# The exponential for the decay rates behind the first copies of the weights, and the first blocks' steps in another order (Mamba-2 and FFN sandwich)

## What was changed

Only the lists in `FIRST` change; no step is added or removed, and the work of each step is the same. On ScalarE `rates:0` (its table load, its wait for all six small loads, the exponential) goes behind `wi_split:0`, the copies of the convolution's and the rates' columns of `in_proj`; `wi_z:0`, the copy of the other 512 columns, goes behind the second piece's codes. On VectorE `rates:0` goes behind `wo_lo:0`. The weights' steps (`dq`, `scale`, `dl`) of all engines are placed anew among those of block 0, and some steps of block 1 change places with their neighbours.

```diff
--- before.py
+++ after.py
@@ -104,46 +104,46 @@
     "pe": """
         xt:1 ip:3 z:3 z:4 ip:4 ip:5 cs:1 z:5 ct:1 seg:4 seg:5 seg:6 gb:1 seg:7 yo:2 xtr:2 st:2 xt:0> yd:2 yt:2
         xtr:3 out:2 yo:3 yd:3 st:3 yt:3 out:3 z:0> z:1> ip:0> ip:1> x1t:1 ip:2> z:2> cs:0> gu:0 ct:0> seg:0>
-        seg:1> seg:2> gu:1 dn:0 gb:0> xtr:0> gu:2 gu:3 yo:0> seg:3> yd:0> st:0> dn:1 dn:2 yt:0> xtr:1> gu:4 gu:5
-        dn:3 yo:1> out:0> yd:1> xt:1> gu:6 dn:4 st:1> yt:1> gu:7 dn:5 gu:8 dn:6 ip:3> out:1> z:3> z:4> dn:7 gu:9
-        dn:8 ip:4> gu:10 ip:5> z:5> cs:1> ct:1> gu:11 seg:4> seg:5> seg:6> seg:7> dn:9 dn:10 gb:1> yo:2> xtr:2>
+        seg:1> seg:2> gu:1 gb:0> xtr:0> dn:0 gu:2 gu:3 yo:0> seg:3> yd:0> st:0> dn:1 dn:2 yt:0> xtr:1> gu:4 gu:5
+        dn:3 yo:1> out:0> yd:1> xt:1> gu:6 dn:4 st:1> yt:1> gu:7 dn:5 gu:8 dn:6 ip:3> out:1> z:3> z:4> dn:7 dn:8
+        gu:9 ip:4> gu:10 ip:5> z:5> cs:1> ct:1> seg:4> gu:11 seg:5> seg:6> seg:7> dn:9 dn:10 gb:1> yo:2> xtr:2>
         gu:12 gu:13 xt:0>> yd:2> st:2> dn:11 yt:2> gu:14 xtr:3> out:2> yo:3> dn:12 yd:3> gu:15 x1t:0> yt:3>
-        dn:13 st:3> out:3> z:0>> z:1>> dn:14 ip:0>> ip:1>> dn:15 x1t:1> ip:2>> z:2>>""",
+        dn:13 st:3> out:3> z:0>> z:1>> dn:14 ip:0>> ip:1>> z:2>> x1t:1> dn:15 ip:2>>""",
     "act": """
-        rates:0 wi_split:0 wi_z:0 dq:0 wo_split:0 xn_split:1 dq:1 dl:0 dq:2 dq:3 dl:1 dq:4 dl:2 taps:3 dl:3 dq:5
-        dt_bias:1 gate:3 gate:4 taps:4 dl:4 taps:5 gate:5 silu:3 silu:4 dq:6 dq:7 dq:8 silu:5 decay_sums:4
-        decay_matrix:4 exps:1 dl:5 decay_sums:5 decay_matrix:5 decay_sums:6 decay_matrix:6 decay_sums:7
-        decay_matrix:7 dl:6 gb_copy:1 dq:9 dq:10 xn_split:0> square:2 yt_split:2 dl:7 dq:11 dl:8 yt_split:3
-        square:3 dl:9 dl:10 dl:11 gate:0> gate:1> taps:0> dt_bias:0> x1_split:1 taps:1> taps:2> gate:2> gelu:0
-        silu:0> silu:1> silu:2> exps:0> split:0 decay_sums:0> decay_matrix:0> decay_sums:1> decay_matrix:1>
-        gelu:1 split:1 gelu:2 gb_copy:0> split:2 decay_sums:2> decay_matrix:2> decay_sums:3> decay_matrix:3>
-        gelu:3 square:0> split:3 yt_split:0> gelu:4 split:4 gelu:5 split:5 xn_split:1> gelu:6 yt_split:1>
-        square:1> split:6 gelu:7 split:7 gelu:8 split:8 taps:3> dt_bias:1> gate:3> gate:4> gelu:9 taps:4>
-        gelu:10 silu:3> taps:5> silu:4> split:9 split:10 gate:5> silu:5> decay_sums:4> exps:1> decay_matrix:4>
-        decay_sums:5> decay_matrix:5> decay_sums:6> decay_matrix:6> decay_sums:7> decay_matrix:7> gelu:11
-        gelu:12 split:11 gb_copy:1> split:12 xn_split:0>> gelu:13 square:2> yt_split:2> split:13 gelu:14 gelu:15
-        split:14 x1_split:0> yt_split:3> split:15 square:3> dt_bias:0>> gate:0>> taps:0>> gate:1>> x1_split:1>
+        wi_split:0 rates:0 dq:0 wo_split:0 dq:1 wi_z:0 dq:2 xn_split:1 dl:0 dq:3 dl:1 dq:4 dq:5 dl:2 taps:3 dl:3
+        dl:4 dt_bias:1 gate:3 gate:4 taps:4 dq:6 dq:7 dq:8 dq:9 dl:5 taps:5 gate:5 silu:3 silu:4 silu:5
+        decay_sums:4 exps:1 decay_matrix:4 decay_sums:5 decay_matrix:5 decay_sums:6 decay_matrix:6 decay_sums:7
+        decay_matrix:7 dl:6 dq:10 gb_copy:1 dq:11 xn_split:0> square:2 yt_split:2 dl:7 dl:8 yt_split:3 square:3
+        dl:9 dl:10 dl:11 gate:0> gate:1> taps:0> dt_bias:0> x1_split:1 taps:1> taps:2> gate:2> silu:0> gelu:0
+        silu:1> silu:2> exps:0> split:0 decay_sums:0> decay_matrix:0> decay_sums:1> decay_matrix:1> gelu:1
+        split:1 gelu:2 gb_copy:0> split:2 decay_sums:2> decay_matrix:2> decay_sums:3> decay_matrix:3> gelu:3
+        square:0> split:3 yt_split:0> gelu:4 split:4 gelu:5 split:5 xn_split:1> gelu:6 yt_split:1> square:1>
+        split:6 gelu:7 split:7 gelu:8 split:8 taps:3> dt_bias:1> gate:3> gate:4> gelu:9 gelu:10 taps:4> split:9
+        silu:3> taps:5> silu:4> split:10 gate:5> silu:5> decay_sums:4> decay_matrix:4> decay_sums:5>
+        decay_matrix:5> decay_sums:6> decay_matrix:6> decay_sums:7> exps:1> decay_matrix:7> gelu:11 gelu:12
+        split:11 gb_copy:1> xn_split:0>> split:12 gelu:13 square:2> yt_split:2> split:13 gelu:14 gelu:15
+        split:14 yt_split:3> square:3> x1_split:0> dt_bias:0>> split:15 gate:0>> gate:1>> taps:0>> x1_split:1>
         taps:1>> taps:2>>""",
     "dve": """
-        stats1:1 xn:1 rates:0 wi_split:0 wo_split:0 dq:0 scale:0 wo_lo:0 dq:1 dl:0 stats1:0> scale:1 xn:0> dq:2
-        xn_split:1 scale:2 dl:1 dq:3 dq:4 scale:3 scale:4 dt_bias:1 conv:3 softplus:1 conv:4 decays:1 conv:5
-        sums:1 dq:5 dl:4 scale:5 dq:6 dq:7 dq:8 dl:5 scale:6 gb_copy:1 dl:3 xdt:2 yoff:2 decayed_products:2
-        decayed_products:3 ydiag:2 state:2 xn_split:0> scale:7 dl:6 xdt:3 yt_split:2 scale:8 dl:2 dq:9 dq:10
-        yoff:3 stats2:2 ydiag:3 ln2:2 scale:9 yt_split:3 dq:11 scale:10 state:3 stats2:3 scale:11 dt_bias:0>
-        ln2:3 x1n:2 dl:7 x1n:3 conv:0> softplus:0> x1_split:1 conv:1> decays:0> conv:2> sums:0> dl:10 inter:0
-        dl:11 dl:8 gb_copy:0> inter:1 decayed_products:0> inter:2 xdt:0> yoff:0> ydiag:0> state:0> inter:3
-        stats1:1> xdt:1> yt_split:0> xn:1> inter:4 decayed_products:1> inter:5 yoff:1> stats2:0> ydiag:1> ln2:0>
-        yt_split:1> inter:6 state:1> xn_split:1> inter:7 dl:9 inter:8 stats2:1> dt_bias:1> ln2:1> conv:3>
-        softplus:1> inter:9 inter:10 conv:4> decays:1> conv:5> sums:1> stats1:0>> gb_copy:1> xn:0>>
-        decayed_products:2> decayed_products:3> inter:11 xdt:2> inter:12 yoff:2> xn_split:0>> ydiag:2> inter:13
-        state:2> x1n:0> x1n:1> yt_split:2> inter:14 xdt:3> yoff:3> stats2:2> ydiag:3> ln2:2> yt_split:3>
-        state:3> inter:15 stats2:3> dt_bias:0>> ln2:3> x1n:2> x1_split:0> x1n:3> conv:0>> x1_split:1> fin:0
-        softplus:0>> ln4:0""",
+        stats1:1 xn:1 wi_split:0 wo_split:0 dq:0 wo_lo:0 rates:0 dq:1 stats1:0> scale:0 scale:1 xn:0> dq:2
+        xn_split:1 scale:2 dq:3 dq:4 scale:3 scale:4 dq:5 dt_bias:1 dl:4 scale:5 conv:3 softplus:1 conv:4
+        decays:1 conv:5 sums:1 dl:5 dq:6 dq:7 dq:8 dq:9 dl:3 gb_copy:1 scale:6 decayed_products:2 xdt:2 yoff:2
+        decayed_products:3 dl:1 dl:2 ydiag:2 state:2 xn_split:0> scale:7 dq:10 xdt:3 yt_split:2 scale:8 dl:0
+        scale:9 dq:11 yoff:3 stats2:2 ydiag:3 ln2:2 dl:7 yt_split:3 state:3 scale:10 stats2:3 scale:11
+        dt_bias:0> ln2:3 dl:6 x1n:2 x1n:3 conv:0> x1_split:1 softplus:0> conv:1> decays:0> conv:2> sums:0> dl:10
+        inter:0 dl:8 dl:11 gb_copy:0> inter:1 decayed_products:0> inter:2 xdt:0> yoff:0> ydiag:0> state:0>
+        inter:3 stats1:1> xdt:1> yt_split:0> xn:1> inter:4 decayed_products:1> inter:5 yoff:1> stats2:0>
+        ydiag:1> ln2:0> yt_split:1> inter:6 state:1> xn_split:1> inter:7 dl:9 inter:8 stats2:1> dt_bias:1>
+        ln2:1> conv:3> inter:9 softplus:1> conv:4> decays:1> inter:10 conv:5> sums:1> stats1:0>> gb_copy:1>
+        decayed_products:2> xn:0>> decayed_products:3> inter:11 xdt:2> inter:12 yoff:2> xn_split:0>> ydiag:2>
+        state:2> inter:13 x1n:0> x1n:1> yt_split:2> inter:14 xdt:3> yoff:3> stats2:2> ydiag:3> ln2:2>
+        yt_split:3> state:3> inter:15 x1n:2> x1_split:0> stats2:3> dt_bias:0>> ln2:3> softplus:0>> x1n:3>
+        conv:0>> x1_split:1> fin:0 ln4:0""",
     "pool": """
         stats1:1 wi_split:0 stats1:0> xdt:2 yoff:2 xdt:3 yoff:3 stats2:2 ln2:2 stats2:3 ln2:3 split:0 split:1
-        xdt:0> split:2 yoff:0> split:3 stats1:1> xdt:1> split:4 yoff:1> split:5 stats2:0> ln2:0> split:6 split:7
-        split:8 stats2:1> stats1:0>> split:9 split:10 xdt:2> yoff:2> split:11 split:12 ln2:1> split:13 xdt:3>
-        yoff:3> stats2:2> ln2:2> split:14 stats2:3> ln2:3> split:15 fin:0""",
+        xdt:0> split:2 yoff:0> split:3 stats1:1> xdt:1> split:4 yoff:1> split:5 stats2:0> split:6 split:7
+        split:8 ln2:0> stats2:1> stats1:0>> split:9 split:10 xdt:2> yoff:2> split:11 split:12 ln2:1> split:13
+        xdt:3> yoff:3> stats2:2> ln2:2> split:14 stats2:3> split:15 ln2:3> fin:0""",
 }
```

## The computation

```python
# u: (4, 1024, 256); 8 heads of 64, d_inner 512, state 128; MLP 2048; fp32
def mamba(u):
    z, xBC, dt = split(u @ in_proj_kernel)            # 512, 768, 8 columns
    xBC = silu(causal_conv4(xBC, conv1d_weight) + conv1d_bias)
    x, B, C = split(xBC)                              # 512, 128, 128
    dt = softplus(dt + dt_bias)
    A = -exp(A_log)                                   # the decay rates, one for each head
    # chunked scan: decays exp(cumsum(dt*A)); Y_diag inside a chunk, Y_off from the state
    Y = scan(x * dt, exp(segsum(dt * A)), B, C) + x * D
    y = Y * silu(z)
    y = y * rsqrt(mean(y * y) + 1e-5) * norm_weight
    return y @ out_proj_kernel
def ffn(x):
    Wg, Wu, Wd = (dequant_nvfp4(packed, scales) for each)   # 4-bit codes, a scale for 32 of them
    return (gelu_tanh(x @ Wg.T) * (x @ Wu.T)) @ Wd.T
x = u
x = x + layernorm(mamba(layernorm(x)))
x = x + layernorm(ffn(layernorm(x)))
```

## Baseline

| | |
|---|---|
| time, median of 3 runs | 1010.66 us (1010.26 to 1011.14) |
| the profiled execution | 1011.39 us, its span 1009.7 us |
| mean granted TensorE clock | 0.97 |
| busy: PE, DVE, ACT, POOL | 922.0 (91%), 791.9 (78%), 594.4 (59%), 338.1 us (33%) |
| chain that ended last | PE 75%, DVE 12%, ACT 6%, issue 4%, DMA 1%, POOL 1% |

### Profiler output for the unedited kernel

How to read it: one execution, slowest core, us unless ns; L and a number is a source line. 1 busy time by engine, 2 the same in 40 slices (tenths; PEclk the granted TensorE clock), 3 DMA queues, 4 the chain that set the end, 5 groups by cost and what they waited for, 6 DMA issues and landing times.

```text
span 1009.7 us, 17011 instructions
## 1 busy us (share of the span) xinstructions
PE 922.0 (91%) x6048; PEld 808.8 (80%) x6048; DVE 791.9 (78%) x2079; ACT 594.4 (59%) x1010; POOL 338.1 (33%) x346
## 2 busy tenths in 40 slices
PE   0547797999999999999999999999999999999987
PEld 0436696888888888888888888888888898888887
DVE  4988776898878978798879978798879888887132
ACT  4774957574737666574737665574738565672222
POOL 2022242334242424334252424334152524233232
PEclk9967898999999999999999999999999999999999
DMA  7300000000000000000000000000000000000000
GB/s 230 115 1 11 1 12 1 12 11 2 11 1 32 1 11 1 12 22 1 12 1 32 2 11 1 12 22 1 12 1 32 1 12 1 1 22 1 1 22 11
DMA packets 13828, 17.64 MB, mean 17 GB/s; under 512 B 1712, under 2 KB 10416, under 8 KB 13744
## 3 DMA queue, kind: packets, MB, share of 16 engines
q1 hardware_dynamic: 12880, 16.53, 5.1%
q10 hardware_dynamic: 864, 0.03, 0.1%
HBM read 12.36 MB, written 4.19 MB: 16 GB/s over the span
## 4 chain that ended last, share of the span: by engine, by line
PE 75%; DVE 12%; ACT 6%; issue 4%; DMA 1%; POOL 1%; ACTq 0%; POOLq 0%; DVEq 0%
PE fb L1077 29%; PE mb L1077 15%; PE db L1077 15%; DVE xc L886 6%; PE mb L1187 5%; PE mb L1178 3%; PE mb L1196 3%; PE mb L1170 2%; PE mb L1202 1%; ACT lmat L635 1%; ACT L702 1%; DMA dsk<-in_d_skip 1%; PE mb L1134 1%; DVE raw L877 1%; PE mb L1160 1%
## 5 line engine op out<-in xcount | busy, mean ns | idle before, releaser
L573 POOL TENSOR_TENSOR hl<-hid,hl 128x512 fp32r<-128x512 f32 (+1 forms) x144 | 169.6, 1179 | 412.7 <-ACT hl L709 412.6
L1077 PE MATMUL fb<-x1t,wg 128*128 128x512 f32 (+1 forms) x864 | 215.5, 385 | 5.4 <-DVE x1t L988 5.4
L1077 PE MATMUL db<-wd,hl 128*128 128x256 f32 x1536 | 217.4, 290 | 2.5 <-POOL hl L573 2.5
L1077 PEld LDWEIGHTS db<-wd,hl 128*128 128x128 f32 x1536 | 197.9, 189 | 18.0 <-issue 10.7
L1077 PE MATMUL fb<-x1t,wu 128*128 128x512 f32 (+1 forms) x864 | 206.7, 375 | 3.4 <-ACT hid L702 3.4
L1077 PEld LDWEIGHTS fb<-x1t,wu 128*128 128x128 f32 x864 | 154.0, 193 | 37.0 <-ACT hid L702 5.2
L1077 PEld LDWEIGHTS fb<-x1t,wg 128*128 128x128 f32 x864 | 146.1, 192 | 30.3 <-DVE x1t L988 6.6
L994 DVE TENSOR_TENSOR hid<-fb,hid 128x512 f32<-128x512 f32 (+1 forms) x144 | 90.2, 627 | 75.5 <-PE fb L1077 67.5
L709 ACT ACTIVATE hl<-hid 128x512 fp32r<-128x512 f32 (+1 forms) x144 | 83.4, 580 | 105.3 <-DVE hid L994 78.9
L886 DVE SCALAR_TENSOR_TENSOR xc<-raw,cw,xc 128x256 f32<-128x256 f32 x288 | 132.8, 529 | 10.8 <-ACT xc L655 9.7
L702 ACT ACTIVATE hid<-fb 128x512 f32<-128x512 f32 (+1 forms) x144 | 78.2, 548 | 86.5 <-PE fb L1077 82.7
(11 more groups left out here) (149 smaller groups left out, 1411.7 us busy)
## 6 DMA issues: line engine op xcount, KB each, us to landing
xin<-in_u SPq DMA_DIRECT2D x16, 256.0 KB, 2.8
out<-xb SPq DMA_DIRECT2D x16, 256.0 KB, 2.2
wi_raw<-in_in_proj SPq DMA_DIRECT2D x2, 644.0 KB, 6.3
wg_raw<-in_packed SPq DMA_DIRECT2D x4, 256.0 KB, 12.2
wg_raw<-in_scales SPq DMA_DIRECT2D x4, 256.0 KB
wu_raw<-in_packed SPq DMA_DIRECT2D x4, 256.0 KB, 12.0
wu_raw<-in_scales SPq DMA_DIRECT2D x4, 256.0 KB
wd_raw<-in_packed SPq DMA_DIRECT2D x4, 256.0 KB, 11.8
```

The source lines that it names most:

```text
L573: pool.tensor_tensor(hl[:, hs, n % 2, 1, :], hid[:, hs, n % 2, :], hl[:, hs, n % 2, 0, :].bitcast(F32), ALU.subtract).then_inc(s["lo"], 1)
L1077: last = pe.matmul(ps, lhs(a, k), rhs(b, k), start=start and n == 0, stop=stop and n == len(todo) - 1, skip_group_check=check)
```

## Timing with the edit

The edit hardly moved the run time (-0.38%).

| | before | after |
|---|---|---|
| time, median of 5 runs | 1010.66 us | 1006.00 us (1005.34 to 1009.69) |
| ratio to before, with its 95% interval | | 0.9962 (0.9945 to 0.9979) |
| the profiled execution, its span | 1011.39, 1009.7 us | 1007.58, 1005.8 us |
| mean granted TensorE clock | 0.97 | 0.971 |
| ScalarE instructions, table loads among them | 1010 | 1011 |

What follows compares the result with a forecast made beforehand. In the first 60 us VectorE (20 to 40 us) and ScalarE (50 to 60 us) were taken as the limit, not TensorE. 1010.66 - 4.8 - 0.3 gives about 1005.5 us; range 1002.5 to 1009.0.

Steps and rivals of the forecast that it cites:

- 3.5 us from the wait for the small loads: Head of ScalarE's list: wi's copy waits only for its own loads, landed near 9.5 us, not the small ones; gives 3.5 us.
- 5.7 us of lead at xnt: VectorE before xnt: earlier wi, gate remainder (1.22 us) moved away, cheaper subtraction; xnt and TensorE's first products start 5.7 us sooner.
- The rival named: xnt copy behind the third piece's words, second-block steps hitting new waits: 6.8 us idle doubles, 1012.7 us; slower given 0.06.
- About 1 us from a collision between VectorE's 16-column subtraction and GpSimd: VectorE's subtraction, 2.31 us while GpSimd works on wi's first 512 columns, should cost some 1 us less.
- 2.4 us given back ahead of the first convolution, and 1.52 won again: VectorE: about 2.4 us more weight steps before the first convolution, partly covered by 1.52 us idled before the second.
- the 4.8 of the forecast: Net lead in the first block, in us, after the weight steps ahead of the first convolution are given back.
- That lead should hold through the block: First block: ScalarE has nearly the same work between taps and decay matrices, so the net 4.8 us lead should hold.
- 0.3 us from the second block: Re-ordered second block: counted as 0.3 us, out of some 6.8 us that TensorE idles from 120 to 180 us.

## Review

### Why the prediction was right in its time and wrong in its steps

The forecast was 1005.5 us with a range of 1002.5 to 1009.0; the measured median is 1006.0 us (ratio 0.9962, 0.9945 to 0.9979), so direction, size and range held. Several steps behind it did not, and their errors cancelled.

**The main cause.** The gain is a lead of some 5 us that the first block's chain through ScalarE, VectorE and TensorE wins ahead of 60 us. Two things make it. The copy of wi, and with it VectorE, starts 3.8 us earlier, as the wait for the small loads no longer stands in front. And ScalarE's way from the dt bias to the second decay sums is rid of weight steps. Three moves in the lists of before are enough: the exponential behind the first copies of wi, and two weight steps of one piece (its codes, from ahead of the dt bias and the gate; its rounded part, from between two decay matrices, the remainder with it) further back. With them the kernel took 0.9946 (0.9933 to 0.9959) of before's time, as much of a gain as the change's 0.9962, and TensorE's first products behind the decay sums started at 51.03 us instead of 57.18. These 6.15 us add up from 4.09 of lead at the first convolution, 1.04 for the codes and 0.94 for the rounded part; 0.08 is left. With the exponential alone the time fell by 2.4 us (0.9974, 0.9963 to 0.9984): the lead was 3.60 us up to the third convolution, and 0.93 of it went to two groups of TensorE's products that ran at half clock longer than before (the second took 2.80 us, against 2.11 before and 1.80 with the three moves). So of the 3.5 us between these two kernels at that point some 2 are the two steps' and about 1 is the clock's.

**3.5 us from the wait for the small loads, and nothing from ScalarE's weight steps: this split was wrong.** With everything changed but the exponential, the kernel still gained 3.0 us (0.9968, 0.9957 to 0.998), and the change with it stood at 0.9962 and 0.996, inside that interval. The two parts gave 2.4 and 3.0 us alone but 3.7 to 4.7 together, since in part they remove the same waits: without the exponential's move VectorE began on wi 2.5 us later than with it, but on xnt's remainder only 0.6 us later, as it then no longer waited for words. (In that trace the small loads landed 1.3 us earlier than in before's, so that some of the wait was gone without the move.) The wi copy's start was well estimated (3.5 us forecast, 3.76 measured), though by luck: the load landed at 7.95 us, not 9.5, and the copy then waited 1.28 us for its table, which the old order had loaded for free while ScalarE waited. The Trainium skill's page "ScalarE: Activation LUTs", section "What ACT_TABLE_LOAD costs", gives 1283 ns for such a load; the trace agrees.

**5.7 us of lead at xnt (the rounding of the normed, transposed input): too large; 4.24 measured.** The measured terms: 3.84 from the start, 1.22 from the gate piece's remainder moved away and 2.14 from the 16-column subtraction make 7.2. Given back are 2.23 us of idle time on VectorE (0.60, 1.17 and 0.46, until words and x landed), 0.52 us on a small step that ran beside GpSimd's work on wi, and 0.17 us of the rates' own step, which ran in a wait before. What was left out was that an engine that starts earlier runs into loads that land when they did before. The rival named, that xnt's rounded part behind the third piece's words would be late, did not come: ScalarE had it done at 22.17 us, VectorE came to it at 25.20 with no idle time.

**About 1 us from a collision between VectorE's 16-column subtraction and GpSimd: right in kind, 2.14 us at the step itself, and worth nothing by itself.** Before, GpSimd's subtraction on wi ran from 15.60 us for 2.97 us, and VectorE's 16-column one, started at 16.28, ended with it (18.57 and 18.59 us):

```profile
15.60 2.97 POOL L537 TENSOR_TENSOR wi<-wi_raw,wi 128x1024 fp32r<-128x1024 f32 x1 [9.62 <-ACT wi L592]
```

The Trainium skill's page "SBUF — State Buffer", section "SBUF: two separate sides", says that VectorE with two SBUF inputs and GpSimd reading SBUF lock each other out for a whole instruction; by that rule the wait lasts to the end of GpSimd's, and the trace agrees. After the change the subtraction took 0.17 us. But with only the copy of wi's first 512 columns (which GpSimd's work follows) placed later, the ratio was 0.999 (0.998 to 1.0): 1.08 us went to another VectorE step beside GpSimd's work, and of 1.17 us of lead at xnt 0.31 us was left at xdt, as TensorE's products in between ran at half clock.

**2.4 us given back ahead of the first convolution, and 1.52 won again: right.** The lead fell from 4.24 to 1.98 us there, by 2.26, and came back to 3.46 at the third, as VectorE no longer idled 1.52 us ahead of the second. As the start at xnt was too high, the net was 3.46 us and not the 4.8 of the forecast.

**"That lead should hold through the block": wrong, it grew.** From the third convolution's copy to xdt it rose from 3.46 to 5.40 us. The rows of the third SiLU on ScalarE, before and then after:

```profile
51.34 0.62 ACT L662 ACTIVATE xc<-xc 128x512 f32<-128x512 f32 x1
```

```profile
46.94 0.63 ACT L662 ACTIVATE xc<-xc 128x512 f32<-128x512 f32 x1 [1.07 <-DVE xc L886]
```

Before, ScalarE came to it 1.6 us behind the end of the third convolution (49.76 us); after, it waited there for VectorE, and the lead was 4.40 us. The rounded part that no longer stands behind the first decay matrix brings the other 0.94. The forecast compared how much work ScalarE has in that stretch, which is nearly equal, and not where it stands. A step costs nothing in front of a wait, and all its time where no wait follows. The codes of pieces 6 to 9, put back into the changed kernel behind the second SiLU, cost nothing (0.9956), since ScalarE would have waited there for the convolution; the 0.94 us behind the first decay matrix held up TensorE.

**0.3 us from the second block: the size was right, but a loss beside it was missed.** From block 1's second half to block 2's sums the lead rises by 0.25 us (3.37 to 3.62). The traces bear this out: it rises by 0.23 to 0.28 us in all four with the new order of block 1, and falls by 0.06 or 0.07 us in the four others with the old one. Ahead of that it falls from 4.94 to 3.37. TensorE's timeline behind the decay sums of block 1, after and then before:

```profile
110.22 1.19 PE L1160 MATMUL mb<-xc 128*128 128x128 f32 x4 [1.73 <-ACT lmat L635]
...
111.64 1.06 PE L1170 MATMUL mb<-ident,xc 128*128 128x128 f32 x4
112.35 1.63 PE L1077 MATMUL db<-wd,hl 128*128 128x256 f32 x6
```

```profile
115.19 0.68 PE L1160 MATMUL mb<-xc 128*128 128x128 f32 x4 [0.51 <-ACT lmat L635]
...
115.92 0.60 PE L1170 MATMUL mb<-ident,xc 128*128 128x128 f32 x4
116.28 0.95 PE L1077 MATMUL fb<-x1t,wg 128*128 128x256 f32 x6
```

After, these products run at half clock: four in 1.19 us, against 0.68, and a group of six in 1.63 us, against 0.95. Windows of after (columns as in the table by stretch: us, PE, PEld, DVE, ACT, POOL, then the granted clock):

```profile
105.00:109.00 4.00, 3.27 (x16) 2.98 (x16) 3.97 (x7) 3.94 (x10) 1.13 (x1) 0.50 0.00 0
109.00:113.00 4.00, 2.77 (x13) 2.81 (x14) 1.60 (x4) 3.45 (x9) 0.00 (x0) 0.50 0.00 0
```

The granted clock is 0.50 of full, 1.2 GHz, through both. Before, the same products ran at full speed. The loss needs no other instruction: the changed kernel with the codes of pieces 6 to 9 put back has the same order here, and its trace takes 31.15 us from block 1's sums to the transposes of its second half, like before (31.17), where after takes 32.74. Its row for the first products:

```profile
109.14 0.68 PE L1160 MATMUL mb<-xc 128*128 128x128 f32 x4 [1.72 <-ACT lmat L635]
```

But the new order of block 1 may well make the loss likelier. It moves the FFN's first product group (`dn:0`) from ahead of these products to behind them, so that TensorE idles 1.72 or 1.73 us in front of them and not 0.43 to 0.51. With the old order they ran at full clock in five traces of five, with the new one in one of four. The kernel with block 1 in its old order points the same way (0.9945, 0.9932 to 0.9957, against 0.9962), but the intervals overlap, so that this stays open.

That the range held rests on these errors lying on both sides: a lead too large at xnt, an unseen gain behind it, an unseen loss of 1.6 us to the clock.

### What to carry to other kernels

When a wait is taken from the head of an in-order engine, follow the lead to the next instruction that waits for a load: here 2.2 of 7.2 us ended there. To place filler work, ask of each slot whether the engine would wait there; 4.2 us of codes were free in front of a wait, and 0.94 us between two dependent steps was not. Two changes that both feed one chain must be run alone and together before either gets the credit, and TensorE's granted clock compared in the stretch between: here it made up about 1 of the 3.5 us between two kernels.

### What the runs showed of the hardware

A lead can be lost to TensorE's clock with no instruction changed. In the stretch from block 1's sums to its second half's transposes, six traces took 31.15 to 31.19 us, and three (the change twice, and the change without the exponential) 32.59 to 32.74 us, with the half clock lasting into the products behind the decay sums, where TensorE was the limit. All three have the new order of block 1, with its longer idle time of TensorE ahead of these products; of the six, five have the old order and one the new. What decides where the half clock ends was not tried. The same happened at 40 us: one group of twelve products took 2.80, 2.11 or 1.80 us, by whether the clock rose near its end, in its middle or near its start, and the two later rises kept ScalarE waiting for it (1.37 and 0.68 us, against 0.18). The landing of the small loads varies too: with the exponential in front of ScalarE's list it ran at 11.54 to 12.88 us in three traces, so that one trace misleads on such a wait by up to 1.3 us.
